# Loading gate and up weights, and rounding the first feed-forward tile, inside the end of the attention layer

## What was changed

SBUF for the gate and up weights (`wg_sb`, `wu_sb`) is now allocated for the whole kernel, and the projection weights `wqT`, `wkT`, `wvT` and the transposed inputs `xhT` of the attention layer are views into it. In the steps 64 to 67 SyncE loads the gate and up weights there, two column blocks a step, after it has waited for the last projection to be done with these buffers and for the stores of the fp8 gate and up weights. The feed-forward layer takes tile 1 first and tile 0 second (`ffn_tile`); tile 1 is loaded in step 65, its statistics are computed on VectorE in unit 3 of step 66 and its rounding in unit 2 of step 69. The second block starts with the load of the second tile and the weights of down. The functions `rsqrt`, `stats` and `quant` are moved out of `vector_b` with their bodies unchanged.

```diff
+def ffn_tile(t):
+    return {0: 1, 1: 0}.get(t, t)
...
 vector_a:
+            if p == NTILE + 2 and u == 3:
+                stats(v, h, then, 0)
+            if p == NTILE + 5 and u == 2:
+                quant(v, h, then, 0)
             if is_tile(T):
                 mask(T, u)
...
 sync_a:
+        if p == NTILE:
+            q.wait_ge(sem["fill"], plan.fill["qk", NTILE // 4 - 1, 15] + 1)
+            q.wait_ge(sem["fill"], plan.fill["v", NTILE - 1, 1] + 1)
+            for slot in range(2):
+                q.wait_ge(sem["wtst" + str(slot)], 16 * 32)
+        if NTILE <= p < NTILE + 4:
+            for icb in (2 * (p - NTILE), 2 * (p - NTILE) + 1):
+                for dst, src in ((h.wg_sb, h.wgTd), (h.wu_sb, h.wuTd)):
+                    q.dma_start(
+                        out=dst.rearrange("p (kc i) -> p kc i", i=INNER)[
+                            :, :, 512 * icb:512 * (icb + 1)],
+                        in_=src[:, 512 * icb:512 * (icb + 1)].rearrange(
+                            "(kc p) n -> p kc n", p=128),
+                    ).then_inc(sem["wguld" + str(icb)], 16)
+        if p == NTILE + 1:
+            st, val = dma_slot("x1st", ffn_tile(0) + 1, 2)
+            q.wait_ge(sem[st], val)
+            q.dma_start(out=h.x1t[0][:], in_=h.x1d[128 * ffn_tile(0):128 * (ffn_tile(0) + 1), :]
+                        ).then_inc(sem["x1ld0"], 16)
...
 vector_b:
-    stats(0)
-    quant(0)
...
 sync_b:
-    load_x1(0)
-    for icb in range(ICB):
-        for dst, src in ((h.wg_sb, h.wgTd), (h.wu_sb, h.wuTd)):
-            q.dma_start(
-                out=dst.rearrange("p (kc i) -> p kc i", i=INNER)[
-                    :, :, 512 * icb:512 * (icb + 1)],
-                in_=src[:, 512 * icb:512 * (icb + 1)].rearrange("(kc p) n -> p kc n", p=128),
-            ).then_inc(sem["wguld" + str(icb)], 16)
-        if icb == 0:
-            load_x1(1)
+    load_x1(1)
...
 build:
+        h.wg_sb = sb("wg_sb", [128, HC * INNER], FP8)
+        h.wu_sb = sb("wu_sb", [128, HC * INNER], FP8)
+        h.wqT = h.wg_sb[:, 0:2 * HC * H].bitcast(BF16)
+        h.wkT = h.wg_sb[:, 2 * HC * H:4 * HC * H].bitcast(BF16)
+        h.wvT = h.wu_sb[:, 0:2 * HC * H].bitcast(BF16)
+        h.xhT = [h.wu_sb[:, (2 + i) * HC * H:(3 + i) * HC * H].bitcast(BF16) for i in range(2)]
+        h.x1t = [sb("x1t0", [128, 1024], BF16)]
+        h.uact = [sb("uact0", [128, 1024], FP16)]
+        h.statsC = [sb("statsC0", [128, 64], F32)]
```

More of the change, by code:

```diff
@@ L356, in tensor_a, with rsqrt @@
                           stop=True).then_inc(sem["fill"], 1)
+def ffn_tile(t):
+    return {0: 1, 1: 0}.get(t, t)
+def rsqrt(v, then, q, a, y):
+    v.tensor_scalar(q[:, y + 1:y + 2], q[:, a:a + 1], EPS, -0.5, ALU.add, ALU.mult)
+    then(v.tensor_scalar(q[:, y + 2:y + 3], q[:, a:a + 1], EPS, None, ALU.add))
+    then(v.tensor_scalar(q[:, y + 3:y + 4].bitcast(I32), q[:, y + 2:y + 3].bitcast(I32),
+                         1, None, ALU.logical_shift_right))
+    then(v.tensor_scalar(q[:, y:y + 1].bitcast(I32), q[:, y + 3:y + 4].bitcast(I32),
+                         -1.0, 1597463007.0, ALU.mult, ALU.add))
+    for it in range(3):
+        then(v.tensor_scalar(q[:, y + 4:y + 5], q[:, y:y + 1], q[:, y:y + 1],
+                             q[:, y + 1:y + 2], ALU.mult, ALU.mult))
+        then(v.tensor_scalar(q[:, y:y + 1], q[:, y + 4:y + 5], 1.5, q[:, y:y + 1],
+                             ALU.add, ALU.mult))
@@ new lines, in stats @@
+def stats(v, h, then, t):
+    q = h.statsC[t % 4]
+    ld, val = dma_slot("x1ld", t + 1, 6)
+    v.wait_ge(h.sem[ld], val)
+    xs = h.x1t[t % 6]
+    v.bn_stats(q[:, 32:38], xs[:, 0:512])
+    v.bn_stats(q[:, 38:44], xs[:, 512:1024])
+    v.reduce_max(q[:, 2:3], xs[:], AX.X)
+    then(v.tensor_reduce(q[:, 3:4], xs[:], AX.X, ALU.min))
+    then(v.bn_aggr(q[:, 0:2], q[:, 32:44]))
+    v.tensor_tensor(q[:, 4:5], q[:, 2:3], q[:, 0:1], ALU.subtract)
+    then(v.tensor_tensor(q[:, 5:6], q[:, 0:1], q[:, 3:4], ALU.subtract))
+    then(v.tensor_tensor(q[:, 5:6], q[:, 4:5], q[:, 5:6], ALU.max))
@@ new lines, in quant @@
+def quant(v, h, then, t):
+    q = h.statsC[t % 4]
+    rsqrt(v, then, q, 1, 6)
+    then(v.tensor_scalar(q[:, 11:12], q[:, 5:6], q[:, 6:7], 1e-5, ALU.mult, ALU.max))
+    v.tensor_scalar(q[:, 16:17], q[:, 11:12], 1.0 / 127.0, None, ALU.mult)
+    then(v.reciprocal(q[:, 12:13], q[:, 11:12]))
+    then(v.tensor_scalar(q[:, 13:14], q[:, 12:13], 127.0, q[:, 6:7], ALU.mult, ALU.mult))
+    v.tensor_tensor(q[:, 17:18], q[:, 16:17], h.dqb[0][:], ALU.mult)
+    v.tensor_tensor(q[:, 18:19], q[:, 16:17], h.dqb[1][:], ALU.mult)
+    then(v.scalar_tensor_tensor(q[:, 14:15], q[:, 0:1], -1.0, q[:, 13:14], ALU.mult,
+                                ALU.mult))
+    then(v.tensor_scalar(q[:, 14:15], q[:, 14:15], MAGIC, None, ALU.add))
+    for hf in range(2):
+        c = slice(512 * hf, 512 * (hf + 1))
+        v.tensor_scalar(h.uact[t % 2][:, c], h.x1t[t % 6][:, c], q[:, 13:14],
+                        q[:, 14:15], ALU.mult, ALU.add).then_inc(h.sem["uact"], 1)
@@ L887, in then @@
         v.wait_ge(sem["v_step"], step)
[L889 to L935, removed]
@@ L955, in out_norm @@
         then(v.bn_aggr(q[:, 24:26], q[:, 44:56]))
-        rsqrt(q, 25, 26)
+        rsqrt(v, then, q, 25, 26)
         if t >= 2:
@@ L981, in vector_b @@
             if icb == 1 and t + 1 < NTILE:
-                stats(t + 1)
+                stats(v, h, then, t + 1)
             if icb == 2 and t + 1 < NTILE:
-                quant(t + 1)
+                quant(v, h, then, t + 1)
             if icb == 4 and t >= 2:
@@ L1054, in load_x1 @@
         q.dma_start(out=h.x1t[t % 6][:],
-                    in_=h.x1d[128 * t:128 * (t + 1), :]).then_inc(sem[ld], 16)
-    load_x1(0)
-    for icb in range(ICB):
-        for dst, src in ((h.wg_sb, h.wgTd), (h.wu_sb, h.wuTd)):
-            q.dma_start(
-                out=dst.rearrange("p (kc i) -> p kc i", i=INNER)[
-                    :, :, 512 * icb:512 * (icb + 1)],
-                in_=src[:, 512 * icb:512 * (icb + 1)].rearrange("(kc p) n -> p kc n", p=128),
-            ).then_inc(sem["wguld" + str(icb)], 16)
-        if icb == 0:
-            load_x1(1)
+                    in_=h.x1d[128 * ffn_tile(t):128 * (ffn_tile(t) + 1), :]).then_inc(sem[ld], 16)
+    load_x1(1)
     for ck in range(ICB):
@@ L1078, in sync_b @@
         so, _ = dma_slot("outst", to + 1, 2)
-        q.dma_start(out=h.yflat[128 * to:128 * (to + 1), :],
+        q.dma_start(out=h.yflat[128 * ffn_tile(to):128 * (ffn_tile(to) + 1), :],
                     in_=h.out_sb[to % 2][:]).then_inc(sem[so], 16)
@@ L1146, in build @@
             h.row0 = sa("row0", [128, 128], BF16)
-            h.wqT = sa("wqT", [128, HC * H], BF16)
-            h.wkT = sa("wkT", [128, HC * H], BF16)
-            h.wvT = sa("wvT", [128, HC * H], BF16)
             h.woT = sa("woT", [128, HC * H], BF16)
@@ L1153, in build @@
             h.Vt = sa("Vt", [128, 8 * VW], BF16)
-            h.xhT = [sa(f"xhT{i}", [128, HC * 512], BF16) for i in range(2)]
             h.xt = [sa(f"xt{i}", [128, 1024], F32) for i in range(3)]
@@ L1209, in build @@
             h.up_ps = [h.psum["PE"][:], h.psum["PF"][:]]
-            h.wg_sb = sc("wg_sb", [128, HC * INNER], FP8)
-            h.wu_sb = sc("wu_sb", [128, HC * INNER], FP8)
             h.wd_sb = sc("wd_sb", [128, IC * H], FP8)
@@ L1214, in build @@
             h.xqT = [sc(f"xqT{i}", [128, 1024], BF16) for i in range(2)]
-            h.x1t = [sc(f"x1t{i}", [128, 1024], BF16) for i in range(6)]
-            h.uact = [sc(f"uact{i}", [128, 1024], FP16) for i in range(2)]
+            h.x1t += [sc(f"x1t{i}", [128, 1024], BF16) for i in range(1, 6)]
+            h.uact += [sc("uact1", [128, 1024], FP16)]
             h.uh = [sc(f"uh{i}", [128, INNER], FP16) for i in range(2)]
@@ L1222, in build @@
             h.hpart = [sc(f"hpart{i}", [128, 8], F32) for i in range(2)]
-            h.statsC = [sc(f"statsC{i}", [128, 64], F32) for i in range(4)]
+            h.statsC += [sc(f"statsC{i}", [128, 64], F32) for i in range(1, 4)]
             with nc.Block() as block:
```

## The program it belongs to

```python
x = x + _layernorm(_L0_attn_ref(_layernorm(x), Wq, Wk, Wv, Wo))          # x: 32 x 2048 x 1024
x = x + _layernorm(_L0_ffn_ref(_layernorm(x), w_gate, w_up, w_down))

# attention: 16 heads of 64; each row sees 128 rows to either side, and row 0;
#            row 0 of a sequence sees all rows
# feed-forward (1024 -> 4096 -> 1024):
_act_quant(x):    scale = 127 / max|x| of the row;  round(x * scale) / scale
_weight_quant(w): scale = 1 / mean|w|;  clip(round(w * scale), -1, 1) / scale
_bitlinear(x, w): _act_quant(x) @ _weight_quant(w).T
ffn(x) = _bitlinear(silu(_bitlinear(x, w_gate)) * _bitlinear(x, w_up), w_down)
```

## Baseline

| What | Value |
|---|---|
| Time, median of 3 runs | 4233.71 us (4233.26 to 4234.67) |
| The profiled execution: its own time | 4234.2 us |
| Span of its slowest core (core 1) | 4232.7 us |
| Spans of all 8 cores | 4223.3 to 4232.7 us |
| TensorE busy | 4105.8 us, 97% of the span |
| VectorE, ScalarE, GpSimd busy | 58%, 49%, 7% |
| TensorE's share of the chain that ended last | 95% |

### Its profile

One profiled execution on the slowest core, in us unless ns is written; L12 is line 12 of the kernel. 1 busy time (PEld: TensorE's weight loads), 2 busy tenths in 40 slices (PEclk: granted clock), 3 DMA queues, 4 the chain that ended last, 5 costly groups with the idle time before them and its releaser, 6 DMA issues.

```text
span 4232.7 us, 82106 instructions; the slowest of 8 cores (4223.3 to 4232.7 us)
## 1 busy us (share of the span) xinstructions
PE 4105.8 (97%) x28322; PEld 2055.4 (49%) x28322; DVE 2441.0 (58%) x5877; ACT 2088.2 (49%) x2782; POOL 282.3 (7%) x198
## 2 busy tenths in 40 slices
PE   5999999999998799999999999999999999999998
PEld 2555555555554344444444444444444444444444
DVE  3666666666655556555555555555555555655554
ACT  2777677677665244444444444444444444444443
POOL 2011211222211000000000000000000000000000
PEclk9999999999998899999999999999999999999999
DMA  9555555555531500000000000000000000000000
GB/s 209 158 152 159 164 163 158 160 157 166 161 100 54 140 16 16 23 16 23 16 16 23 16 23 16 23 16 16 23 16 23 16 20 19 16 23 16 23 11 21
DMA packets 117086, 273.75 MB, mean 65 GB/s; under 512 B 10188, under 2 KB 51148, under 8 KB 116688
## 3 DMA queue, kind: packets, MB, share of 16 engines
q1 hardware_dynamic: 108368, 260.10, 20.2%
q0 software_dynamic: 8320, 8.39, 1.4%
HBM read 213.93 MB, written 62.91 MB: 65 GB/s over the span
## 4 chain that ended last, share of the span: by engine, by line
PE 95%; DVE 2%; issue 1%; ACT 1%; POOL 1%; DMA 0%; DVEq 0%; POOLq 0%; ACTq 0%; SPq 0%
PE PA L868 21%; PE W L309 11%; PE PC L839 10%; PE PE L848 10%; PE PF L848 10%; PE PD L839 10%; PE W L337 6%; PE W L325 5%; PE PB L819 3%; PE S L195 2%; PE AV L224 2%; PE W L233 2%; PE W L272 1%; PE AV L220 1%; PE W L255 0%
## 5 line engine op out<-in xcount | busy, mean ns | idle before, releaser
L868 PE MATMUL PA<-wd_sb,hqT 128*128 128x512 fp8e4 x4096 | 967.4, 379 | 3.0 <-ACT d_sb L1021 1.8
L868 PEld LDWEIGHTS PA<-wd_sb,hqT 128*128 128x128 bf16 x4096 | 379.3, 98 | 366.0 <-issue 3.3
L1042 ACT ACTIVATE hqT<-PB,cm 128x512 bf16<-128x512 f32 x512 | 350.0, 684 | 385.0 <-PE PB L819 385.0
L1030 ACT ACTIVATE gs_sb<-PD,czero,statsC 128x512 bf16<-128x512 f32 x256 | 199.7, 780 | 652.8 <-PE PD L839 648.6
L839 PE MATMUL PC<-wg_sb,xqT 128*128 128x512 fp8e4 x2048 | 485.5, 380 | 2.5 <-ACT xqT L1000 2.5
L1030 ACT ACTIVATE gs_sb<-PC,czero,statsC 128x512 bf16<-128x512 f32 x256 | 199.6, 780 | 581.3 <-PE PC L839 581.3
L848 PE MATMUL PF<-wu_sb,xqT 128*128 128x512 fp8e4 x2048 | 483.8, 379 | 0.5 <-DVE Hb L975 0.5
L848 PE MATMUL PE<-wu_sb,xqT 128*128 128x512 fp8e4 x2048 | 484.1, 379 | 0.0
L839 PE MATMUL PD<-wg_sb,xqT 128*128 128x512 fp8e4 x2048 | 483.8, 379 | 0.0
L975 DVE SCALAR_TENSOR_TENSOR Hb<-gs_sb,statsC,PF 128x512 bf16<-128x512 bf16 x256 | 190.4, 744 | 492.9 <-PE PF L848 492.9
L975 DVE SCALAR_TENSOR_TENSOR Hb<-gs_sb,statsC,PE 128x512 bf16<-128x512 bf16 x256 | 191.2, 747 | 421.8 <-PE PE L848 402.6
(11 more groups left out here) (145 smaller groups left out, 4746.9 us busy)
## 6 DMA issues: line engine op xcount, KB each, us to landing
xt<-x SPq DMA_DIRECT2D x64, 512.0 KB, 6.8
wld<-wg SPq DMA_DIRECT2D x64, 512.0 KB, 4.4
xr<-x SPq DMA_DIRECT2D x64, 512.0 KB, 7.5
wld<-wu SPq DMA_DIRECT2D x64, 512.0 KB, 4.6
wld<-wd SPq DMA_DIRECT2D x64, 512.0 KB, 4.3
y<-out_sb SPq DMA_DIRECT2D x64, 512.0 KB, 2.9
x1t<-x1d SPq DMA_DIRECT2D x64, 256.0 KB, 3.3
x1d<-x1s SPq DMA_DIRECT2D x60, 256.0 KB, 5.0
```

Of the source, the lines that this page charges most:

```text
L868: mm = t_.matmul(ps["PA"][:, 512 * hf:512 * (hf + 1)], h.hqT[c % 4][:, 128 * j:128 * (j + 1)], h.wd_sb[:, H * ic + 512 * hf:H * ic + 512 * ...
L1030: s_.activation(h.gs_sb[b % 2][:], h.gate_ps[b % 2], AF.Silu, scale=h.statsC[t % 4][:, 17:18], bias=h.czero[:]).then_inc(sem["silu"], 1)
L1042: s_.activation(h.hqT[c % 4][:], ps["PB"][:, 512 * (u % 2):512 * (u % 2) + 512], AF.Identity, bias=h.cm1536[:]).then_inc(sem["flip_e"], 1)
```

## Measured

Change in run time: -0.3%.

The changed kernel takes 4221.28 us (median of 8 executions) beside 4234.0 us (8 executions) for the kernel before: ratio 0.997, 95% interval 0.9958 to 0.9981. The medians further on leave out executions above 4400 us, of every kernel, in which the cores of one die or of both show a lower clock (without them, 4221.13 us after and 4233.88 us before).

The account below looks back on a forecast made before the run. The hand-over from attention to feed-forward was taken as bound by a chain of waits, not TensorE's throughput; 13.2 us removed less 0.7 us for delay and collisions gave 12.5 us, so 4221 us, 8 in 10 between 4217 and 4226.

Parts of the forecast that it names:

- 13.2 us off this chain: Hand-over to feed-forward: tile 0's load, statistics and rounding leave the path; first transpose at 1402.45 instead of 1415.63.
- the statistics in front of an attention step: Attention layer: 4.55 us of VectorE before a mask with a 4.33 us wait, costing some 0.2 us.
- colliding transfers: Four attention steps: 2 MB weight transfers share the queue with residual loads and result stores; 0.5 us allowed.
- The step that was too short: Hand-over: TensorE already busy 10.00 of 10 us during the weights' load, so moving the 8 MB gains nothing more.
- the weights most likely being ready: Hand-over: gate weights most likely ready beside the rounded tile, so the first transpose waits only for the last store.
- The small terms: Attention layer: 0.2 us for the statistics' delay and 0.5 us for all collisions, 0.7 us off the gain.
- The first transpose was expected 0.2 us after the store lands: Hand-over: last store lands at 1402.24 us, first transpose would start near 1402.45.
- The rounding fitted into VectorE's idle stretch: Attention layer: rounding of about 5.2 us fits into an idle VectorE stretch of 8.83 us.
- the strongest way to a slower kernel: Attention steps: each 2 MB burst holds up its step for 9 us; 23 us more, 4257 us; slower 0.03.

## Looking back

### Why the prediction was right

**The main cause.** The forecast was 4221 us, the measurement 4221.28. The kernel became faster because the load, the statistics and the rounding of the first feed-forward tile no longer stand one after the other between the last store of the attention layer and the first transpose. On the mean of eight cores this stretch went from 14.55 to 2.20 us, 12.35 us less; the kernel's time fell by 12.7 us. The forecast took 13.2 us off this chain and gave 0.7 us back (0.2 us for the statistics in front of an attention step, 0.5 us for colliding transfers), 12.5 us in all.

**What each part is worth.** With the weights loaded early and the tile left at the hand-over, the kernel took 4234.46 us beside 4234.28 for the kernel before: nothing. With the weights and the load of the tile early, it took 4230.41 us; with the rounding early too, which is the change, 4221.13 us. So the load of the tile brings some 4 us (4.05) and its statistics and rounding some 9 us (9.28), near the 3.39 and 9.7 us that these steps took in the chain before. The second figure is good to some 0.4 us only, since the kernel before took 4233.88 us when it was measured beside the change and 4234.28 us beside the other kernels. Of the 4.05 us, the stretch from the store to the first transpose accounts for 3.3 (14.80 to 11.53 us, mean of eight cores). The Trainium skill says in "DMA: Bandwidth & Descriptors", section "Rules for kernel authors", that a transfer should be issued early and waited for late, so that its fixed cost overlaps with compute. The trace agrees for the tile's load, with these 3.3 us; but most of the gain here is VectorE work moved early, not a transfer.

**The step that was too short.** The forecast said that TensorE had been running through the weights' load with hardly a gap, and that nothing more is gained by taking that load away from the hand-over. The first half held, and so did the second so long as the tile's chain stands. But the chain was what hid the load: in its 14 to 15 us the first weights arrived. With the tile rounded early and the weights still loaded at the hand-over the kernel took 4229.78 us, a gain of 4.5 us only, because on its slowest core the gate blocks then started 4.8 us apart, as their weights came, and TensorE waited for the first gate block (4.8 to 7.7 us after the transpose instead of 3.48) and for most of those after it. On the mean of eight cores, one execution of each kernel, this made the way from the first transpose to the end 6.9 us longer than in the change. The early weights are thus worth nothing without the early rounding, and 8.65 us with it (4229.78 - 4221.13). The forecast had both and came out right; it counted on the weights most likely being ready and did not say how much hung on that.

**The small terms.** The first transpose was expected 0.2 us after the store lands; it came 0.82 us after, so on the slowest core the chain lost 12.6 us (14.79 to 2.20), 0.6 us less than the forecast took off. The rounding fitted into VectorE's idle stretch as forecast, with 3.31 us of it left. Against that the statistics cost the attention layer about 0.2 us, as expected: the two steps from VectorE's normalization in front of them to the mask behind them lie 4.94 us apart (1342.17 to 1347.11), and 4.75 us before (1342.62 to 1347.37). For collisions of the 2 MB weight transfers with attention 0.5 us had been allowed, and the strongest way to a slower kernel was that each would hold up its step for an estimated 9 us. No such cost shows: with the weights early the last store is issued on the latest core at 1400.27 us, in the change at 1400.38, before at 1400.84. So the mechanism was right, but that the sum meets the measurement to 0.3 us is partly luck: 0.6 us too much taken off the chain and 0.5 us set aside for nothing that shows nearly cancel.

**Not tried.** Whether the 8.65 us would come back if only a part of the weights, say the first two blocks, were loaded early was not run.

### What to carry to other kernels

At a border between two phases, list everything that the first instruction of the next phase waits for, and how long each takes from the border: the chain of waits shows only the longest. Of two waits that run side by side, taking out the longer alone gains only the difference, and taking out the shorter alone nothing; here 4.5 and 0 us alone made 12.7 us together. An engine that idles late in the phase before can take the next phase's first steps at little cost: here VectorE had a wait of 4.33 us and one of 8.83 us, and the steps moved into them cost the attention layer about 0.2 us.

### What the runs showed of the hardware

The cores do the same work, but the last store of the attention layer is issued between 1392.0 and 1400.8 us on the eight cores of the kernel before. The order goes with the granted clock of TensorE from 1300 to 1390 us, before the first of them issues it: 0.85 to 0.87 on the three cores that store at 1392.0 to 1392.5 us, 0.81 on the four that store at 1395.4 to 1398.2, 0.77 on the last. The changed kernel shows it again: 0.87 and 0.89 on the cores that store at 1392.8 and 1395.0, 0.81 on the three from 1397.7 to 1398.3, 0.77 on the three at 1400.3 and 1400.4. The busy times of core 1 (the latest) and core 2 (among the earliest) of the kernel before, in this order, from 1300 to 1340 us:

```profile
1300.00:1340.00 40.00, 30.94 (x439) 19.83 (x435) 24.19 (x53) 21.93 (x28) 5.26 (x3) 0.80 0.13 41
...
1300.00:1340.00 40.00, 28.56 (x456) 18.79 (x458) 26.18 (x54) 23.79 (x29) 7.13 (x3) 0.91 0.21 61
```

Some 3 us of the 8.7 us between these two cores were there by their last group of projection matmuls (from 1298.13 and 1294.92 us), with a granted clock of 1.00 on both from 1270 to 1300 us, so the clock does not account for this part. After it TensorE is busy only in part, and its granted clock from 1300 to 1340 us is 0.80 on one core and 0.91 on the other. The Trainium skill's page "TensorE: Matmul & The Clock Gate", section "What's actually happening", says that TensorE falls from 2.4 to 1.2 GHz when idle and returns when busy. The trace agrees: in the ten microseconds from 1400 the granted clock of core 1 is 0.50, that is 1.2 GHz, with no matmul in them, and the first gate block after it, from 1419.11, took 3.57 us, where a later one at a granted clock of 1.00 takes 1.73. Since the time is that of the slowest core, one slow core among eight sets it; that the clock, and not something that goes along with it, makes the spread is argued from these rows and was not tested.
